# Attention products from packed float16 words, and part of the row work moved to ScalarE and GpSimd

## What was changed

Each float32 word of `g_row`, `r_col` and `Y` is now a pair of float16 values, the high half of the number in the upper 16 bits and the rest in the lower. The coefficient tile is made by the same VectorE operation on the words (the second step a multiplication by the mask), and TensorE reads its two halves with a stride of two and makes three float16 products in place of one float32 product. The splitting before that is shared by VectorE, ScalarE and GpSimd. For the rows of the first five blocks ScalarE scales the sums, and GpSimd adds x and makes the low half.

```diff
+C_LIFT = 10.0
+Y_LIFT = 8.25
+BELOW = 1.0 - 2.0 ** -11
...
+    AIDED = 5
...
+        r_word = sb("r_word", [P, NK])
+        halves_of = lambda w: w.bitcast(F16).rearrange("p (n v) -> p n v", v=2)
+        g_hi, g_lo = (halves_of(g_row[:])[:, :, v] for v in (1, 0))
+        r_hi, r_lo = (halves_of(r_word[:])[:, :, v] for v in (1, 0))
+        c_hi, c_lo = (c[:].bitcast(F16).rearrange("p r (n v) -> p r n v", v=2)[:, :, :, v] for v in (1, 0))
+        y_hi, y_lo = (Y[:].bitcast(F16)[:, :, v * D:v * D + D] for v in range(2))
+        yf = rows[:, :, 0:D]
...
+        g_raw = [w[:].rearrange("p t d -> p (t d)") for w in (xs, xn2)]
...
+            for q in range(1, NK // 4):                                    # GpSimd
+                pool.wait_ge(yh_made, q + 1)
+                pool.tensor_tensor(y_lo[:, 4 * q:4 * q + 4], yf[:, 4 * q:4 * q + 4], y_hi[:, 4 * q:4 * q + 4],
+                                   ALU.subtract).then_inc(yl_made, 1)
+            for b in range(1, NB):
+                pool.wait_ge(ghi_made, b + 1)
+                part = slice(ST * b, ST * b + ST)
+                pool.tensor_tensor(g_lo[:, part], g_raw[b % 2], g_hi[:, part], ALU.subtract).then_inc(glo_made, 1)
+
             load_adj(3, 1)
...
+            def add_own(s):
+                part = slice(s * TS, s * TS + TS)
+                pool.wait_ge(att_ready, s + 1)
+                if s == 0:
+                    pool.wait_ge(xn_in, 16)
+                pool.tensor_tensor(x2[:, part], x2[:, part], xs[:], ALU.add).then_inc(xs_ready, 1)
+
+            def low_rows(s):
+                part = slice(s * TS, s * TS + TS)
+                pool.wait_ge(xtok_ready, s + 1)
+                pool.tensor_tensor(rows16[:, part, D:2 * D], xn2[:], rows16[:, part, 0:D], ALU.subtract).then_inc(xld_ready, 1)
+
             for s in range(4, NS):
+                add_own(s - 4)
+                low_rows(s - 4)
                 load_adj(s, s % 2)
...
             def g_part(b):                                                 # ScalarE
                 act.wait_ge(f1row_ready, b + 1)
-                act.activation(g_row[:, ST * b:ST * b + ST], bank[:, ROWS[b % len(ROWS)], :],
+                if b == 2:
+                    act.wait_ge(glo_first, 1)
+                need(act, glo_made, b - 2)
+                act.activation(g_raw[b % 2], bank[:, ROWS[b % len(ROWS)], :],
                                ACT.Exp, bias=bias_g[:], scale=STEEP).then_inc(grow_ready, 1)
+                act.wait_ge(grow_ready, b + 1)
+                act.activation(g_hi[:, ST * b:ST * b + ST], g_raw[b % 2], ACT.Copy, scale=BELOW).then_inc(ghi_made, 1)
...
             def post_b(s):
+                if s < AIDED:
+                    act.wait_ge(rinv_ready, s + 1)
+                    need(act, xs_ready, s)
+                    for t in range(TS):
+                        ins = act.activation(xs[:, t], sums[:, t // 2, t % 2, 0:D], ACT.Identity, scale=rinv[:, t:t + 1])
+                    ins.then_inc(att_ready, 1)
+                    return
...
-                            act.activation(Y[:, k, 0:D - 1], x_j[:, k, 0:D - 1], ACT.Identity, bias=nmru[:, k:k + 1],
-                                           scale=ru[:, k:k + 1]).then_inc(y_rows, 1)
+                            act.activation(yf[:, k, 0:D - 1], x_j[:, k, 0:D - 1], ACT.Identity, bias=nmru[:, k:k + 1],
+                                           scale=ru[:, k:k + 1]).then_inc(yf_made, 1)
+                            if k % 4 == 3:
+                                act.wait_ge(yf_made, k + 1 - AHEAD)
+                                act.activation(y_hi[:, k - 3:k + 1], yf[:, k - 3:k + 1], ACT.Copy).then_inc(yh_made, 1)
...
+            def row_chunk(q):                                              # VectorE
+                for k in range(4 * q, 4 * q + 4):
+                    ins = dve.tensor_scalar(yf[:, k, 0:D - 1], x_j[:, k, 0:D - 1], mv1[:, k, 0:1], ru[:, k:k + 1],
+                                            ALU.subtract, ALU.mult)
+                link(ins)
+                dve.tensor_copy(y_hi[:, 4 * q:4 * q + 4], yf[:, 4 * q:4 * q + 4]).then_inc(yh_made, 1)
+
+            row_chunk(0)
+            dve.wait_ge(yh_made, 1)
+            dve.tensor_tensor(y_lo[:, 0:4], yf[:, 0:4], y_hi[:, 0:4], ALU.subtract).then_inc(yl_first, 1)
+            dve.wait_ge(ghi_made, 1)
+            dve.tensor_tensor(g_lo[:, 0:ST], g_raw[0], g_hi[:, 0:ST], ALU.subtract).then_inc(glo_first, 1)
+            row_chunk(1)
...
-                        dve.wait_ge(grow_ready, 1 if first else NB)
+                        dve.wait_ge(glo_first, 1)
+                        need(dve, glo_made, 0 if first else NB - 1)
...
-                        g_row[:, s * ST:s * ST + ST].rearrange("p (s i) -> p s i", i=32), r_col[:, k:k + 1],
-                        at[:, par, :, k // 4, k % 4, :], ALU.max, ALU.min).then_inc(c_ready, 1)
+                        g_row[:, s * ST:s * ST + ST].rearrange("p (s i) -> p s i", i=32), r_word[:, k:k + 1],
+                        at[:, par, :, k // 4, k % 4, :], ALU.max, ALU.mult).then_inc(c_ready, 1)
...
-                    if not first and k == 10:
-                        dve.wait_ge(xn_in, 16)
-                        need(dve, x2_kept, s - 1)
+                    if s > AIDED and k == 10:
+                        need(dve, x2_kept, s - 1 - AIDED)
                         post_sum(s - 1)
                     if not first and k in BN:
                         post_b(s - 1, BN.index(k))
-                    if not first and k == 23:
+                    if s > AIDED and k == 23:
                         post_c(s - 1)
...
-                    mm(bank[:, par, :], Y[:, k], c[:, (s * NK + k) % CR], start=(k == 0), stop=(k == NK - 1)).then_inc(c_used, 1)
+                    hi, lo = (w[:, (s * NK + k) % CR] for w in (c_hi, c_lo))
+                    mm(bank[:, par, :], y_hi[:, k], hi, start=(k == 0), stop=False)
+                    mm(bank[:, par, :], y_hi[:, k], lo, start=False, stop=False)
+                    mm(bank[:, par, :], y_lo[:, k], hi, start=False, stop=(k == NK - 1)).then_inc(c_used, 1)
```

More of the change, by code:

```diff
@@ L276, in gnn_moe_kernel @@
         all_ready = sem("all_ready")
-        y_rows = sem("y_rows")
+        yf_made = sem("yf_made")
+        yh_made = sem("yh_made")
+        yl_first = sem("yl_first")
+        yl_made = sem("yl_made")
+        ghi_made = sem("ghi_made")
+        glo_first = sem("glo_first")
+        glo_made = sem("glo_made")
         w_step = sem("w_step")
@@ L384, in _ @@
             sp.wait_ge(c_used, NK)
-            sp.wait_ge(y_rows, NK + 1)
+            sp.wait_ge(yh_made, NK // 4)
             sp.wait_ge(S_ready, 1)
@@ L449, in _ @@
             pool.tensor_scalar(all_h[:, D:D + 1], ident[:, D - 1:D], float(N), None, ALU.mult)
-            pool.tensor_scalar(steep_e[:], ident[:, D - 1:D], -3e38, None, ALU.mult)
+            pool.tensor_scalar(steep_e[:], ident[:, D - 1:D], -1e25, None, ALU.mult)
             pool.tensor_copy(back[:, D:D + 1], ident[:, D - 1:D]).then_inc(pool_step, 1)
@@ L540, in _ @@
                     pool.iota(fill[:, :, D].bitcast(I32), [[P, YR * TP]], base=2 * N, channel_multiplier=1).then_inc(fill_made, 1)
+            add_own(AIDED - 1)
+            low_rows(AIDED - 1)
             pool.wait_ge(filled, 48)
@@ L632, in post_c @@
             def post_c(s):
-                if s < NS - 1:
-                    act.wait_ge(x2_kept, s + 1)
+                if AIDED <= s < NS - 1:
+                    act.wait_ge(x2_kept, s - AIDED + 1)
                 need(act, xld_ready, s)
@@ L638, in post_c @@
                 for t in range(TS):
-                    ins = act.activation(xn2[:, t], xs[:, t], ACT.Identity, bias=nmr[:, t:t + 1], scale=rs2[:, t:t + 1])
+                    own = x2[:, s * TS + t] if s < AIDED else xs[:, t]
+                    ins = act.activation(xn2[:, t], own, ACT.Identity, bias=nmr[:, t:t + 1], scale=rs2[:, t:t + 1])
                 ins.then_inc(xn2_ready, 1)
@@ L703, in supertile @@
                         act.activation(b2hl[0:1], b2_raw, ACT.Copy, scale=W_SCALE).then_inc(b2_hi, 1)
-            act.wait_ge(y_rows, AHEAD + 1)
+            act.wait_ge(yh_made, AHEAD // 4)
             supertile(0, first=True)
@@ L826, in _ @@
             link(tt(tmp[:, 4:5], tmp[:, 3:4], tmp[:, 2:3], ALU.max))
-            link(dve.tensor_scalar(tmp[:, 5:6], tmp[:, 4:5], STEEP, None, ALU.mult))
+            link(dve.tensor_scalar(tmp[:, 5:6], tmp[:, 4:5], STEEP, -C_LIFT, ALU.mult, ALU.add))
             dve.scalar_tensor_tensor(bias_g[:], tmp[:, 1:2], STEEP, tmp[:, 5:6], ALU.mult, ALU.subtract)
             dve.scalar_tensor_tensor(bias_r[:], F2, STEEP, tmp[:, 5:6], ALU.mult, ALU.subtract)
-            dve.tensor_scalar(bias_u[:], F2, -1.0, None, ALU.mult).then_inc(bias_ready, 1)
+            dve.tensor_scalar(bias_u[:], F2, -1.0, Y_LIFT, ALU.mult, ALU.add).then_inc(bias_ready, 1)
             turn(0, 2, 0)
             dve.wait_ge(ru_exp, 2)
```

(39 more changed lines are left out.)

## What the kernel has to compute

```python
def gnn(inlayer, inlayer2, adj_mat, W, b, w1, b1, w2, b2):      # N, D, H = 4096, 128, 128
    h = inlayer2 @ W.T + b
    f1, f2 = h @ w1 + b1, h @ w2 + b2
    logits = f1[:, None] + f2[None, :]
    bias_mat = -1e9 * (1.0 - (adj_mat > 0))
    coefs = softmax(leaky_relu(logits, 0.01) + bias_mat, axis=-1)
    return coefs @ inlayer

def ffn(x, gate_w, gate_b, W1, b1, W2, b2):                     # E, H = 8, 256
    probs = softmax(x @ gate_w + gate_b)
    cw = the two largest probs of each row, zero elsewhere
    return sum(cw[:, e, None] * (gelu(x @ W1[e] + b1[e]) @ W2[e] + b2[e]) for e in range(8))

x = x + gnn(layernorm(x), inlayer2, adj, ...)
x = x + ffn(layernorm(x), ...)
```

## Baseline

| what | before |
|---|---|
| time, median of three runs | 453.17 us |
| span of the profiled execution | 451.8 us |
| TensorE busy | 405.8 us, 90% |
| VectorE busy | 361.5 us, 80% |
| ScalarE busy | 183.2 us, 41% |
| GpSimd busy | 182.3 us, 40% |
| first and last start of a coefficient tile | 48.5 and 302.1 us |
| block 1 starts | 79.06 us |
| one plain block (148.09 to 177.41 us) | 29.3 us |
| in 146 to 176 us: TensorE, VectorE, ScalarE, GpSimd busy | 29.52, 29.76, 5.50, 5.96 us |
| granted TensorE clock, 40 to 300 us | 1.00 |
| last attention product starts | 306.82 us |
| VectorE waits for x in block 1 | 1.72 us |
| GpSimd add of 128x512 float32, in the expert stage | 1.59 and 1.85 us |

### One profiled run, no edit

How to read it: one execution, slowest core, us unless ns; L and a number is a source line. 1 busy time by engine, 2 the same in 40 slices (tenths; PEclk the granted TensorE clock), 3 DMA queues, 4 the chain that set the end, 5 groups by cost and what they waited for, 6 DMA issues and landing times.

```text
span 451.8 us, 6802 instructions
## 1 busy us (share of the span) xinstructions
PE 405.8 (90%) x2190; PEld 223.3 (49%) x2190; DVE 361.5 (80%) x855; ACT 183.2 (41%) x318; POOL 182.3 (40%) x226
## 2 busy tenths in 40 slices
PE   2799899999997999999999999997869799989981
PEld 2693343534532544544344445444557566665651
DVE  0345978989999999999999999975747677775784
ACT  0709961112520121123122041338667766657750
POOL 8930600201000402002007777177004677778791
PEclk9999999999999999999999999998969999999996
DMA  5999999999990999999921111011501333327154
GB/s 183 212 106 105 105 106 114 216 164 185 99 91 0 88 131 218 135 131 103 106 20 43 48 42 44 11 50 49 151 0 37 91 91 91 103 88 225 47 168 130
DMA packets 48597, 46.64 MB, mean 103 GB/s; under 512 B 4802, under 2 KB 44498, under 8 KB 48307
## 3 DMA queue, kind: packets, MB, share of 16 engines
q0 software_dynamic: 21440, 26.19, 46.9%
q1 hardware_dynamic: 26370, 19.99, 16.5%
q10 hardware_dynamic: 752, 0.02, 0.1%
HBM read 82.92 MB, written 13.59 MB: 214 GB/s over the span
## 4 chain that ended last, share of the span: by engine, by line
PE 43%; DVE 34%; DMA 9%; ACT 8%; issue 3%; POOL 1%; SPq 0%; ACTq 0%; DVEq 0%
DVE c L1063 20%; PE bank L1334 18%; DVE maskT L789 5%; DMA x<-in_x 4%; PE bank L1227 3%; DMA share<-in_L_gnn_inlayer 3%; PE bank L1380 2%; ACT maskT L669 2%; PE bank L1412 2%; PE bank L1431 1%; ACT share L598 1%; PE bank L1394 1%; PE bank L1396 1%; PE bank L1395 1%; PE bank L1433 1%
## 5 line engine op out<-in xcount | busy, mean ns | idle before, releaser
L1334 PE MATMUL bank<-c,Y 128*128 128x512 f32 x512 | 230.8, 599 | 6.8 <-DVE c L1063 6.1
L1063 DVE SCALAR_TENSOR_TENSOR c<-g_row,r_col,maskT 128x512 f32<-128x512 f32 x256 | 178.6, 739 | 6.6 <-PE bank L1334 5.0
L1334 PEld LDWEIGHTS bank<-c,Y 128*128 128x128 f32 x512 | 93.7, 190 | 125.7 <-issue 83.9
L531 POOL DMA_INDIRECT choice_y<-Y,mask x62 | 68.1, 1099 | 46.7 <-DVE Y L1134 29.0
L516 POOL DMA_INDIRECT sorted_x<-rows,share x48 | 52.8, 1100 | 52.9 <-DVE share L1023 39.0
L464 POOL DMA_DIRECT2D mask<-in_adj x24 | 15.6, 658 | 135.1 <-DVE maskT L789 135.1
L789 DVE STREAM_TRANSPOSE maskT<-mask 128x1024 uint32<-128x1024 uint32 x32 | 39.4, 1234 | 0.0
L1140 DVE SCALAR_TENSOR_TENSOR maskT<-mask,maskT 128x1024 f16<-128x1024 f32 x16 | 20.3, 1270 | 22.4 <-ACT maskT L669 22.4
L726 ACT ACTIVATE g_row<-bank,b1T 128x256 f32<-128x256 f32 x62 | 26.0, 470 | 6.6 <-PE bank L1396 6.6
L1123 DVE TENSOR_SCALAR g_row<-g_row 128x512 f16<-128x512 f32 x31 | 13.5, 436 | 18.5 <-ACT g_row L726 14.4
L719 ACT ACTIVATE mask<-bank 128x512 f16<-128x512 f16 x31 | 18.5, 598 | 18.3 <-PE bank L1380 17.7
(11 more groups left out here) (209 smaller groups left out, 631.1 us busy)
## 6 DMA issues: line engine op xcount, KB each, us to landing
mask<-in_adj POOLq DMA_DIRECT2D x24, 512.0 KB, 18.8
mask<-in_adj POOLq DMA_DIRECT2D x32, 128.0 KB, 25.8
mask<-sorted_x SPq DMA_DIRECT2D x31, 132.0 KB, 2.2
sorted_x<-share SPq DMA_DIRECT2D x2, 1584.0 KB, 35.0
maskT<-choice_y SPq DMA_DIRECT2D x10, 256.0 KB, 4.6
share<-in_L_gnn_inlayer SPq DMA_DIRECT2D x2, 1024.0 KB, 9.8
share<-in_x POOLq DMA_DIRECT2D x8, 256.0 KB, 11.9
out<-x SPq DMA_DIRECT2D x8, 256.0 KB, 2.7
```

Of the source, the lines that this page charges most:

```text
L531: pool.indirect_dma_start(out=choice_y, out_offset=bass.IndirectOffsetOnAxis(ap=xt_id[:, t % XR, i, D:D + 1].bitcast(U32), axis=0), in_=y_ ...
L1063: dve.scalar_tensor_tensor(c[:, (s * NK + k) % CR].rearrange("p (s i) -> p s i", i=32), g_row[:, s * ST:s * ST + ST].rearrange("p (s i) -> ...
L1334: mm(bank[:, par, :], Y[:, k], c[:, (s * NK + k) % CR], start=(k == 0), stop=(k == NK - 1)).then_inc(c_used, 1)
```

## Forecast, written ahead of the run

The prediction took VectorE alone to set the pace once TensorE had slack. Its terms, -8.2 -3 -1 +1.4, were summed to about -10.5 us, giving 443 us, range 438 to 450.

## Timing with the edit

Run time went up by 0.62%.

| what | before | after |
|---|---|---|
| time, median | 453.17 us | 455.92 us (20 runs) |
| ratio to before, run side by side, 95% interval | | 1.0062 [1.0041, 1.0082] |
| span of the profiled execution | 451.8 us | 453.0 us |
| TensorE, VectorE, GpSimd busy | 405.8, 361.5, 182.3 us | 369.6, 373.1, 214.8 us |
| first and last start of a coefficient tile | 48.54, 302.08 us | 50.81, 305.62 us |

The change is slower by 2.8 us. TensorE got its slack, 36 us less busy, and VectorE, from which work was taken, is 11.6 us longer busy.

What follows compares the result with a forecast made beforehand.

Steps and rivals of the forecast that it cites:

- block 1 starts 1.4 us later than before: Start of block 1: near 80.5 instead of 79.1 us, since GpSimd's seven low parts of g must be done first.
- The start of the first block: Before the first block: VectorE has some 2.5 us more to do, for casts and low halves.
- five blocks save 1.65 us each, 8.2 in all: Five attention blocks: VectorE loses the scaled sum (1.04 us in the chain) and the rows' low half (about 0.6).
- the drain shrinks by about 3 us: Behind the last coefficient tile, where TensorE ended about 5.7 us behind VectorE: the loop's drain shrinks by about 3.
- the wait for x: Block 1: it gets its 1.7 us wait for x back in part.
- Three float16 products: Attention blocks: products of 512 columns start 0.22 us apart, about 0.65 us a tile, so TensorE gets slack.
- The strongest way named to the other side: Attention blocks: TensorE's clock falls for long stretches, 0.65 us become 1.3, about 490 us; slower overall had 0.08.
- The milder way: Block 1: GpSimd's subtractions run twice as long and hold it back by 10 us, about 453 us; no own chance.

## Looking back

### Why the prediction was wrong

**The main cause.** In block 0 GpSimd now makes 14 low halves by a subtraction of two operands in SBUF, and VectorE's coefficient operation also reads two. The two shut each other out. VectorE, the engine that sets the pace, lost about 12.8 us to these 14: its 256 tiles took 195.0 us, and 182.2 with fills in the place of those subtractions (178.6 before the change). One of them took 5.9 us while GpSimd did five subtractions in 5.6 us. With these 14 operations replaced by fills at the same places, which read nothing and leave those low halves out, block 0 fell from 39.3 to 31.2 us and the kernel from 0.6% slower than before to 0.7% faster (0.9934 [0.9905, 0.9962]). Moved to VectorE itself they cost less than on GpSimd: ratio 1.0001, block 0 at 37.2 us. And 14 such subtractions put into the old kernel lengthened its tiles by 8.3 us (its time by no more than noise, 454.17 against 453.62 us), where 14.2 us of fills lengthened them by nothing. In the traces of the two kernels and of six variants of them, 54 tiles are longer than 0.8 us, 17 of them with the change and none before it, and each of the 54 ran beside a GpSimd operation of 128x512 with two operands in SBUF.

The Trainium skill, "SBUF — State Buffer", section "Who interferes with whom", says this: a VectorE instruction with two SBUF inputs contends with a GpSimd instruction that reads SBUF, not with one that only writes, because its second input comes over the read interface that both share. This case agrees on who meets whom: tiles of 5.9 us beside subtractions, no tile over 0.8 us beside fills, and transpositions, with one input, 1.23 us either way. That it is the reading and not the arithmetic of the subtraction is the reason that the Trainium skill gives; no run here had a GpSimd operation of this size with one input, and the small ones in the traces (128x128 and less) left tiles at 0.79 us or below.

**Step: block 1 starts 1.4 us later than before.** It starts 9.1 us later (90.12 instead of 81.02 us). The step counted when the low parts would be ready, 1.7 us each on GpSimd, and treated that as GpSimd's own time off VectorE's path. That was the failing step: the seven low parts of g took 1.3 to 1.8 us each, about as put, but they and the seven of `Y` held up VectorE, whose tiles in block 0 took 36.3 us, and 23.9 with fills instead (single durations added). The start of the first block was rightly put 2.5 us later (2.3 measured), and with the subtractions as fills block 1 started at 81.9 us, 0.9 later than before; without the exclusion the step would have held. One figure beside it was misread: 79.06 us, given as the start of block 1 before, is the first tile behind the last transposition of block 0, with three tiles of that block to come; block 1 began at 81.02.

**Step: five blocks save 1.65 us each, 8.2 in all.** The terms taken off VectorE were right: 1.04 us for scaling the sums and adding x, 0.6 for the low half of the rows. But what replaces them are two GpSimd operations with SBUF inputs (1.28 and 1.15 us), each of which holds the coefficient operation back. In block 3 of the kernel after (GpSimd, then the tiles that meet it):

```profile
163.03 1.28 POOL L568 TENSOR_TENSOR x<-x,xs 128x512 f32<-128x512 f32 x1 [4.29 <-ACT xs L679]
163.49 4.01 DVE L1135 SCALAR_TENSOR_TENSOR c<-g_row,r_word,maskT 128x512 f32<-128x512 f32 x5
...
175.56 1.15 POOL L574 TENSOR_TENSOR rows<-xn,rows 128x512 f16<-128x512 f32 x1 [11.25 <-ACT rows L701]
176.14 4.43 DVE L1135 SCALAR_TENSOR_TENSOR c<-g_row,r_word,maskT 128x512 f32<-128x512 f32 x6
```

Undisturbed, five tiles take 3.37 us and six 4.01, so the two cost about 0.7 and 0.4 us. In block 2 the tiles beside them lasted 1.76 and 1.64 us, a cost of 1.0 and 0.9, and that block even grew, from 35.0 to 35.4 us. A plain block went from 29.3 to 28.8 us. With the row work put back on VectorE, five blocks took 157.2 us instead of 155.2, so sharing it is worth 2.0 us, not 8.2. Of the 6.2 us that are missing, 5.2 are in the coefficient tiles of these blocks, which together took 123.0 us with the shared row work and 117.9 with all of it on VectorE. With the low half as a fill a plain block took another 0.4 us less.

**Step: the drain shrinks by about 3 us.** It shrank by 1.1: the last product ended 5.76 us behind the start of the last tile before and 4.66 us after. In the 5.76 us lay twelve float16 products of the expert stage, 2.6 us, which TensorE does between the last tiles. They aren't part of what the change makes shorter, and had been counted with it.

**The sum.** Last tile against before: start +2.3, block 0 +6.8, blocks 1 to 5 -4.3 (1.7 of it the wait for x, which the late start of block 1 swallowed), the rest -1.3; that makes +3.5 us. The drain takes 1.1 off and the expert stage behind it another 1.2, so the profiled execution is 1.2 us longer; +2.8 us were timed as the difference of the medians, where -10.5 had been predicted (the four terms given for it, -8.2, -3, -1 and +1.4, add up to -10.8). Most of the distance lies in two terms: 7.7 us in the start of block 1 and 6.2 in the five blocks.

**What was right.** Three float16 products take about 0.68 us a tile, where 0.65 had been put (they start 0.23 us apart at the full clock), TensorE gets slack and VectorE alone sets the pace. By itself the slack buys nothing in a plain block, where VectorE had been as full as TensorE (29.76 of 30 us): with all row work back on VectorE such a block takes 29.31 us, before the change 29.32.

**The strongest way named to the other side** was the clock at its lower level for long stretches. The granted clock was 0.50, the lower of the two levels (1.2 GHz), between 52 and 56 us, after TensorE had stood idle for 3.6 us until the first coefficient tile came; there the products started 0.43 us apart, 1.3 us a tile as the prediction had put it. Around that stretch it was 0.79 and 0.86, from 60 to 146 us 1.00, from 146 to 176 us 0.95 and then 1.00 up to 330 us. It mattered little: with the change VectorE waited 0.7 us for TensorE in block 0, and even with the subtractions as fills only 4.6 us, where the kernel before had 5.0. The milder way, GpSimd holding block 1 back, had nearly the right time (453 us) by luck, for a wrong reason: the subtractions did not run twice as long, they stopped VectorE.

**Left open.** From the last tile to the end the profiles show 147.4 us with the change, 149.7 before, 151.3 with the subtractions on VectorE and 150.9 with fills, for the same expert stage. These differences of some 2 us either way aren't explained. Nor is it known why the engines alternated tile by tile in one stretch and five subtractions passed before one tile in another.

### What to carry to other kernels

Work taken off a full engine isn't free on an idle one: ask whether the two can run side by side at all. Here an operation of GpSimd with SBUF inputs cost VectorE about 0.4 to 1.0 us each (12.8 us for 14 of them in block 0, 0.4 and 0.7 for the two of a plain block), so a move that takes 1.65 us off VectorE gave 0.4. Look at the longest instance of the pacing operation, not at its median: a median of 743 ns with a longest of 5,895 ns showed where to look.

### What the runs showed of the hardware

- GpSimd can keep VectorE's two-input operation out over several instructions in a row: one 128x512 tile lasted 5.89 us beside five subtractions of 5.60 us together. In other stretches they alternate, a tile of about 1.6 us with each subtraction of 1.6 us; undisturbed they take 0.74 and 1.15 us.
- A fill by GpSimd (3.5 us, 128x4096 float32) leaves that operation at 0.74 us, and a transposition of VectorE (1.23 us) is untouched by a GpSimd subtraction.
- TensorE reads one half of each 32-bit word, a float16 operand with a stride of two, at 0.23 us for 512 columns, nearly as fast as a dense one (0.22), both at the full granted clock.
